# Down-projection weights of two experts in one 128-partition tile

## What was changed

The down weights of a pair of experts are one tile of 128 partitions by three blocks of 512 columns: the first 128 inner rows of the even expert, then a block that holds the last 64 inner rows of the even expert on partitions 0 to 63 and the last 64 of the odd one on partitions 64 to 127, then the first 128 rows of the odd expert. One transfer brings a pair (it was one for each expert), and it has a semaphore of its own, so the split of the gate/up weights no longer waits for the down weights. The split works on half a pair of 128 x 768 at a time, one expert earlier in the loop than before, in three buffers. The hidden rows are transposed in windows of 128 and 64 columns (for odd experts the inner columns are rolled by 64 on the host), and the down product takes three matmuls over 128 rows and three over 64.

```diff
-        dn = [sb(f"down{i}", [IC, 2, T]) for i in range(NB)]
+        dn = [sb(f"down{i}", [P, 3 * T]) for i in range(ND)]
...
-        dn_hi, dn_lo = ([sb(f"down_{part}{i}", [IC, 2, T], F32R) for i in range(NW)] for part in ("hi", "lo"))
+        dn_hi, dn_lo = ([sb(f"down_{part}{i}", [P, 3 * T], F32R) for i in range(ND)] for part in ("hi", "lo"))
...
-                if k:
-                    w.wait_ge(dn_lo_ok, e_ - NB + 1)
-                e.dma_start(dn[i][:, :, :], a["down"][e_]).then_inc(weights_of[i], 16)
+                if e_ % 2 == 0:
+                    pair = e_ // 2
+                    if pair >= ND:
+                        w.wait_ge(dn_lo_ok, 2 * (pair - ND) + 2)
+                    e.dma_start(dn[pair % ND][:, :], a["down"][pair]).then_inc(down_of[pair % ND], 16)
...
-                w.wait_ge(dn_lo_ok, min(e_ + 4, NEXP))
+                w.wait_ge(dn_lo_ok, min(e_ + 5, NEXP))
...
-                for n in range(2):
-                    m = e.transpose(bk[0:IC, n * P:(n + 1) * P], hid[u % 2][:, n * IC:(n + 1) * IC], ident[:, :])
+                windows = ((P, 2 * P), (0, P)) if u // 2 % 2 else ((0, P), (P, INNER))
+                for lo, hi in windows:
+                    m = e.transpose(bk[0:hi - lo, lo // P * P:lo // P * P + P], hid[u % 2][:, lo:hi], ident[:, :])
...
-                w.wait_ge(dn_lo_ok, e_ + 1)
-                for c in range(2):
-                    e.matmul(bk[:, :], ht_hi[u % 2][:, c, :], dn_hi[nw][:, c, :], start=c == 0, stop=False)
-                    e.matmul(bk[:, :], ht_hi[u % 2][:, c, :], dn_lo[nw][:, c, :], start=False, stop=False)
-                    m = e.matmul(bk[:, :], ht_lo[u % 2][:, c, :], dn_hi[nw][:, c, :], start=False, stop=c == 1)
+                w.wait_ge(dn_lo_ok, 2 * pair + 2)
+                e.matmul(bk[:, :], ht_hi[u % 2][:, odd, :], hi[:, first], start=True, stop=False)
+                e.matmul(bk[:, :], ht_hi[u % 2][:, odd, :], lo[:, first], start=False, stop=False)
+                e.matmul(bk[:, :], ht_lo[u % 2][:, odd, :], hi[:, first], start=False, stop=False)
+                h_hi, h_lo = ht_hi[u % 2][at:at + IR, 1 - odd, :], ht_lo[u % 2][at:at + IR, 1 - odd, :]
+                e.matmul(bk[:, :], h_hi, hi[at:at + IR, rest], start=False, stop=False)
+                e.matmul(bk[:, :], h_hi, lo[at:at + IR, rest], start=False, stop=False)
+                m = e.matmul(bk[:, :], h_lo, hi[at:at + IR, rest], start=False, stop=True)
...
-                w.wait_ge(weights_of[i], 32 * (e_ // NB + 1))
+                w.wait_ge(weights_of[i], 16 * (e_ // NB + 1))
...
-                e.tensor_copy(dn_hi[nw][:, :, :], dn[i][:, :, :]).then_inc(dn_hi_ok, 1)
...
+                e.tensor_copy(dn_hi[i][:, cols], dn[i][:, cols]).then_inc(dn_hi_ok, 1)
...
-                if t % 2 == 0 and 0 <= (t + 4) // 2 < NEXP:
-                    split_down((t + 4) // 2)
-                if t % 2 and 0 <= (t + 3) // 2 < NEXP:
-                    down_rest((t + 3) // 2)
+                if t % 2 == 0 and (t + 6) // 2 < NEXP:
+                    split_down((t + 6) // 2)
+                if t % 2 and (t + 5) // 2 < NEXP:
+                    down_rest((t + 5) // 2)
```

More of the change, by code:

```diff
@@ L147, in build @@
     INNER = dims["INNER"]
-    IC = INNER // 2
+    IR = INNER - P
     ROW = T + 1 + NEXP
@@ L161, in build @@
     NI = 6
+    ND = 3
     BC = NHEAD * C
@@ L262, in build @@
         weights_of = [sem(f"expert_weights_in{i}") for i in range(NB)]
+        down_of = [sem(f"down_pair_in{i}") for i in range(ND)]
         rows_of = [sem(f"expert_rows_in{i}") for i in range(NB)]
@@ L375, in build @@
         gu = [sb(f"gate_up{i}", [P, C, 2 * INNER]) for i in range(NB)]
-        dn = [sb(f"down{i}", [IC, 2, T]) for i in range(NB)]
+        dn = [sb(f"down{i}", [P, 3 * T]) for i in range(ND)]
         xe = [sb(f"x_slots{i}", [P, 2, ROW]) for i in range(NB)]
         gu_hi, gu_lo = ([sb(f"gate_up_{part}{i}", [P, C, 2 * INNER], F32R) for i in range(NW)] for part in ("hi", "lo"))
-        dn_hi, dn_lo = ([sb(f"down_{part}{i}", [IC, 2, T], F32R) for i in range(NW)] for part in ("hi", "lo"))
+        dn_hi, dn_lo = ([sb(f"down_{part}{i}", [P, 3 * T], F32R) for i in range(ND)] for part in ("hi", "lo"))
         xt_hi, xt_lo = ([sb(f"x_slots_t_{part}{i}", [P, C, P], F32R) for i in range(3)] for part in ("hi", "lo"))
         act_g = [sb(f"silu{i}", [P, INNER]) for i in range(2)]
-        hid = [sb(f"hidden{i}", [P, INNER]) for i in range(2)]
-        ht_hi, ht_lo = ([sb(f"hidden_t_{part}{i}", [IC, 2, P], F32R) for i in range(2)] for part in ("hi", "lo"))
+        hid = [sb(f"hidden{i}", [P, 2 * P]) for i in range(2)]
+        ht_hi, ht_lo = ([sb(f"hidden_t_{part}{i}", [P, 2, P], F32R) for i in range(2)] for part in ("hi", "lo"))
         ye = [sb(f"y_slots{i}", [P, 2, T]) for i in range(NY)]
@@ L810, in down @@
                 e_ = u // 2
-                nw = e_ % NW
+                pair, odd = divmod(e_, 2)
+                at = odd * IR
+                hi, lo = dn_hi[pair % ND], dn_lo[pair % ND]
+                first = slice(odd * 2 * T, odd * 2 * T + T)
+                rest = slice(T, 2 * T)
                 bk = psum[6 + u % 2]
@@ L1019, in turn_hidden @@
                     w.wait_ge(full[6 + u % 2], full_a[6 + u % 2] + u // 2)
-                e.copy(ht_hi[u % 2][:, :, :], psum[4 + u % 2][0:IC, 0:2 * P].rearrange("p (n q) -> p n q", n=2)).then_inc(
+                e.copy(ht_hi[u % 2][:, :, :], psum[4 + u % 2][:, 0:2 * P].rearrange("p (n q) -> p n q", n=2)).then_inc(
                     ht_hi_ok, 1)
@@ L1325, in up @@
                     w.wait_ge(full[4 + u % 2], full_a[4 + u % 2] + u // 2)
-                e.tensor_tensor(hid[u % 2][:, :], psum[2 + u % 2][:, INNER:2 * INNER], act_g[u % 2][:, :],
+                at = u // 2 % 2 * IR
+                e.tensor_tensor(hid[u % 2][:, at:at + INNER], psum[2 + u % 2][:, INNER:2 * INNER], act_g[u % 2][:, :],
                                 ALU.mult).then_inc(free[2 + u % 2], 1)
@@ L1332, in turn_hidden @@
                     w.wait_ge(full[6 + u % 2], full_a[6 + u % 2] + u // 2)
-                e.tensor_tensor(ht_lo[u % 2][:, :, :], psum[4 + u % 2][0:IC, 0:2 * P].rearrange("p (n q) -> p n q", n=2),
+                e.tensor_tensor(ht_lo[u % 2][:, :, :], psum[4 + u % 2][:, 0:2 * P].rearrange("p (n q) -> p n q", n=2),
                                 ht_hi[u % 2][:, :, :].bitcast(F32), ALU.subtract).then_inc(free[4 + u % 2], 1)
@@ L1341, in gate_up_rest, with split_down, down_rest @@
                                 ALU.subtract).then_inc(gu_lo_ok, 1)
[L1343 to L1347, removed]
-                    w.wait_ge(full[6 + u % 2], full_a[6 + u % 2] + u // 2 + 1)
-                    w.wait_ge(dn_lo_ok, e_ - NW + 1)
-                e.tensor_copy(dn_hi[nw][:, :, :], dn[i][:, :, :]).then_inc(dn_hi_ok, 1)
[L1352 to L1355, removed]
+            def split_down(part):
+                pair, cols = part // 2, slice(part % 2 * 3 * T // 2, (part % 2 + 1) * 3 * T // 2)
+                i = pair % ND
+                w.wait_ge(down_of[i], 16 * (pair // ND + 1))
+                if pair >= ND:
+                    u = 4 * (pair - ND) + 3
+                    w.wait_ge(full[6 + u % 2], full_a[6 + u % 2] + u // 2 + 1)
+                    w.wait_ge(dn_lo_ok, part - 2 * ND + 1)
+                e.tensor_copy(dn_hi[i][:, cols], dn[i][:, cols]).then_inc(dn_hi_ok, 1)
+            def down_rest(part):
+                pair, cols = part // 2, slice(part % 2 * 3 * T // 2, (part % 2 + 1) * 3 * T // 2)
+                i = pair % ND
+                w.wait_ge(dn_hi_ok, part + 1)
+                e.tensor_tensor(dn_lo[i][:, cols], dn[i][:, cols], dn_hi[i][:, cols].bitcast(F32),
                                 ALU.subtract).then_inc(dn_lo_ok, 1)
@@ L1527 @@
     gate_up = np.concatenate([n(L1_ffn_gate_proj), n(L1_ffn_up_proj)], axis=2)
+    odd_order = np.roll(np.arange(INNER), INNER - P)
+    gate_up[1::2] = gate_up[1::2][:, :, np.concatenate([odd_order, INNER + odd_order])]
     gate_up = gate_up.reshape(NEXP, D // P, P, 2 * INNER).transpose(0, 2, 1, 3)
-    down = n(L1_ffn_down_proj).reshape(NEXP, 2, INNER // 2, D).transpose(0, 2, 1, 3)
+    down = n(L1_ffn_down_proj)
+    down = np.concatenate([down[0::2, :P], np.concatenate([down[0::2, P:], down[1::2, P:]], axis=1), down[1::2, :P]], axis=2)
     arrays = {
```

## The computation

```python
probs = jax.nn.softmax(logits.astype(jnp.float32), axis=-1)
topw, topi = jax.lax.top_k(probs, TOPK)                  # 8 of 64 experts
xe = jnp.zeros((E, CAP, d), x.dtype).at[se, pos].set(xf[tok], mode='drop')
h = jax.nn.silu(jnp.einsum('ecd,edi->eci', xe, gate_proj)) * jnp.einsum('ecd,edi->eci', xe, up_proj)
ye = jnp.einsum('eci,eid->ecd', h, down_proj)            # i = 192, d = 512
contrib = jnp.where(valid[:, None], ye[se, posc], 0.0) * flat_w[order][:, None]
out = jnp.zeros((m, d), x.dtype).at[tok].add(contrib)
```

## Baseline

| | before |
|---|---|
| median of 3 runs | 1827.08 us (1819.81 to 1835.28) |
| the profiled execution | 1839.78 us, its span 1838.0 us |
| granted TensorE clock, mean over the span | 0.937 |
| busy, share of the span | PE 88%, weight loads 56%, VectorE 66%, ScalarE 52%, GpSimd 42% |
| DMA | 311.91 MB, 148337 packets, mean 170 GB/s |

### One profiled run, no edit

How to read it: one execution, slowest core, us unless ns; L and a number is a source line. 1 busy time by engine, 2 the same in 40 slices (tenths; PEclk the granted TensorE clock), 3 DMA queues, 4 the chain that set the end, 5 groups by cost and what they waited for, 6 DMA issues and landing times. The chain is left out here.

```text
span 1838.0 us, 25073 instructions
## 1 busy us (share of the span) xinstructions
PE 1609.1 (88%) x8144; PEld 1037.4 (56%) x8144; DVE 1208.1 (66%) x2738; ACT 962.6 (52%) x1938; POOL 779.0 (42%) x825
## 2 busy tenths in 40 slices
PE   5799999989989999999999988419999999999994
PEld 2454455444444454454444443219988888888883
DVE  2477778677767867767777766217766666666662
ACT  3355766565655655655665634216555545555552
POOL 4122236345445455455455445552333333333333
PEclk8889999999999999999999989659999999999997
DMA  9957655353453353352342240048999999999995
GB/s 324 296 164 232 224 141 153 117 168 123 127 176 108 126 176 96 96 160 81 86 135 68 56 105 23 16 149 251 261 255 258 242 246 266 232 257 261 240 228 68
DMA packets 148337, 311.91 MB, mean 170 GB/s; under 512 B 27674, under 2 KB 37786, under 8 KB 148208
## 3 DMA queue, kind: packets, MB, share of 16 engines
q1 hardware_dynamic: 109296, 238.89, 42.3%
q0 software_dynamic: 38912, 71.43, 18.5%
HBM read 141.25 MB, written 155.91 MB: 162 GB/s over the span
## 5 line engine op out<-in xcount | busy, mean ns | idle before, releaser
L1192 DVE TENSOR_REDUCE max_col<-bank 128x1 f32<-128x512 f32 x512 | 340.7, 683 | 172.5 <-PE bank L677 156.8
L956 ACT ACTIVATE p_t<-bank 128x512 f32<-128x512 f32 x512 | 294.1, 596 | 212.5 <-PE bank L686 189.8
L1503 POOL DMA_INDIRECT out_rows<-y_slots,row_ids x128 | 203.2, 1587 | 401.1 <-issue 364.9
L1462 POOL DMA_INDIRECT slot_rows<-row,slot_i x256 | 255.1, 996 | 77.7 <-issue 76.9
L686 PE MATMUL bank<-q_stack,k_stack 98*128 98x512 f32 x512 | 278.1, 545 | 5.9 <-ACT p_t L956 4.1
L1450 POOL TENSOR_TENSOR p_sum<-p_t 128x512 f32<-128x512 f32 x128 | 168.3, 1321 | 210.9 <-ACT p_t L956 209.1
L677 PE MATMUL bank<-k_stack,q_stack 96*128 96x512 f32 x512 | 213.8, 419 | 4.7 <-DVE max_col L1192 4.4
L1319 DVE TENSOR_TENSOR x_slots_t_lo<-bank,x_slots_t_hi 128x512 fp32r<-128x512 f32 x128 | 88.0, 687 | 192.7 <-ACT x_slots_t_hi L1008 180.5
L795 PE MATMUL bank<-gate_up_hi,x_slots_t_hi 128*128 128x384 f32 x512 | 187.0, 365 | 28.2 <-DVE x_slots_t_lo L1319 27.8
L686 PEld LDWEIGHTS bank<-q_stack,k_stack 98*128 98x128 f32 x512 | 98.4, 193 | 192.4 <-issue 166.0
L1028 ACT ACTIVATE y_slots<-bank,x_slots 128x512 f32<-128x512 f32 x128 | 88.4, 691 | 200.8 <-DMA out_rows<-y_slots,row_ids 166.1
(11 more groups left out here) (178 smaller groups left out, 3098.2 us busy)
## 6 DMA issues: line engine op xcount, KB each, us to landing
gate_up<-in_gate_up SPq DMA_DIRECT2D x64, 768.0 KB
slot_rows<-row SPq DMA_DIRECT2D x64, 577.0 KB, 8.5
x_slots<-slot_rows SPq DMA_DIRECT2D x64, 577.0 KB
k_stack<-prob SPq DMA_DIRECT2D x192, 128.0 KB, 3.8
down<-in_down SPq DMA_DIRECT2D x64, 384.0 KB
q_stack<-x_t SPq DMA_DIRECT2D x128, 128.0 KB
x<-in_x SPq DMA_DIRECT2D x16, 512.0 KB, 3.6
ctx<-in_ctx SPq DMA_DIRECT2D x16, 512.0 KB, 4.0
```

Source lines behind the costliest of these rows:

```text
L956: e.activation(p_t[step % 2][:, h, :], psum[n % 2][:, :], ACT.Exp, scale=SCALE).then_inc(free[n % 2], 1)
L1192: e.tensor_reduce(max_col[quad % 2][:, h, c:c + 1], psum[2 + n % 2][:, :], X, ALU.max, negate=True).then_inc(free[2 + n % 2], 1)
L1462: e.indirect_dma_start(out=slots_dram, in_=rows[b % 2][:, k, :], in_offset=None, out_offset=bass.IndirectOffsetOnAxis(ap=slot_i[b % 2][:, ...
L1503: e.indirect_dma_start(out=out, out_offset=bass.IndirectOffsetOnAxis(ap=row_ids[e_ % NI][:, q, :].bitcast(U32), axis=0), in_=ye[e_ % NY][: ...
```

## Timing with the edit

Run time stayed within half a per cent, up by 0.44%.

| | before | after |
|---|---|---|
| median | 1830.67 us (42 runs) | 1837.81 us (42 runs, 1828.14 to 1853.41) |
| ratio | | 1.0044, 95% interval 1.0028 to 1.006 |
| the profiled execution, its span | 1839.78, 1838.0 us | 1825.65, 1823.8 us |
| first transpose of slots to the end of the span | 603.5 us | 602.5 us |

The changed kernel is 0.44% slower, some 8 us. The profiled execution of after was the shortest of all its executions, that of before one of its longer ones, so the two spans stand in the wrong order. The stretch before the loop, which has the same instructions in both, makes that difference: the first transpose starts at 1234.5 us in one and at 1221.4 us in the other. The two loops are equally long, though TensorE waits in one and not in the other.

The account below looks back on a forecast made before the run. The prediction took the adds of the results to the output to bound the expert loop. It counted next to nothing for VectorE's shorter passes and 5 us for lighter DMA: 1827 less 5, 1822 us, between 1804 and 1836.

Parts of the forecast that it names:

- What bounds the loop: Expert loop: the chain of adds to the output takes 7.8 us and more of each expert's 9.1 us.
- The transfers: Down-weight loads: same bytes, some 1,500 packets fewer; a DMA share 1% lighter would end the loop 5 us earlier.
- strongest way to the other side: Pair's 768 KB burst lands on an add: 0.5 us more per landing, 32 us, 1859 us; slower by over 1% 0.12.
- keeps its six down matmuls: TensorE in the expert loop: six down matmuls of 512 columns and two transposes stay; no cost was counted.
- The gain: Expert loop: 5 us if the DMA share became 1% lighter; next to nothing from VectorE's 30 us less work.

Follow-up runs that it names:

- the second profile of before: The kernel before, unchanged, run and profiled once more: 1805.74 us (one run).

## Looking back

### Why the prediction was wrong

The main cause of the slowdown is that the down weights of two experts come as one transfer of 768 KB with every second expert, a burst that holds up the adds to the output. With that transfer split into two of 384 KB, one for each expert, and all else of the change kept, the kernel took 0.9995 of the time before (0.9963 to 1.0027), where the changed kernel beside it took 1.0115 (1.0076 to 1.0154): 1802.7 against 1823.0 us. The reverse confirms it: the old kernel with nothing changed but the time of issue, two experts' down weights (two transfers) together, took 1.0226. A second price came on top: down matmuls that go from 128 rows to 64 and back slow TensorE. With neither, in the new layout, the kernel took 0.9884.

**What bounds the loop: right.** The prediction had the adds to the output set the pace, each expert's being issued when those of the one before have landed. In the traces of the old and of the changed kernel each expert's first add starts about 1.1 us after the last packet of the adds before it, in 63 of 63 cases, with its rows long ready. Splitting one load transfer changed the time by more than 1% without touching a compute engine's work; making TensorE slower in the old kernel, by 64-row matmuls in its second half, left the time where it was (0.9985, 0.9948 to 1.0022).

**The transfers: the step that failed.** The prediction counted bytes and packets ("the bytes of the down weights stay", fewer packets, "the loop would end 5 us earlier") and not when the packets are in the way. The burst is bad even at equal bytes, because the gain and the loss are unequal. From an expert's second add to the next expert's first one it takes 8.4 us behind the burst and 6.2 us in the expert without down weights (medians over the loop), against 6.9 and 7.2 us with the transfer split; the shortest such gap in any of these kernels was 5.4 us. What the burst costs one expert, the other does not win back: the mean gap is 7.44 us with the burst and 7.17 us without, 17 us over 63 gaps, where the times differ by 20 us. In the old kernel with the two experts' weights together, and in a profile without, it is 7.84 and 7.23 us, which makes 38 us, as the times do. The prediction named this as its strongest way to the other side, with 0.5 us for each expert and 32 us; it left it out of its sum, and it gave slower by over 1% only 0.12. The outcome, +0.44% over 42 runs, lies 2 us above the range.

In the Trainium skill, "DMA: Bandwidth & Descriptors", section "Rules for kernel authors", the rule for the largest bandwidth is 128 partitions and at least 1 MiB in one DMA. By it one transfer of 768 KB comes nearer to the largest bandwidth than two of 384 KB. For the time of this kernel the runs show the opposite, 1823.0 against 1802.7 us: the landing of another queue's adds counts here, and the two transfers are an expert apart.

**TensorE "keeps its six down matmuls": an unpriced step.** The count stayed, the price did not. Each change between 128 and 64 rows costs 0.19 us; with six changes for a unit (128 slots of an expert) instead of two the unit went from 4.50 to 5.27 us. Two changes make a unit 0.37 us longer, 47 us over 128 units. In the first profile of the changed kernel nearly all of it was hidden: TensorE's waits behind the adds went from 27.8 to 0.5 us over the loop, and its clock was granted at 1.00 (2.4 GHz) from 1340 to 1500 us where it had been 0.98 with pauses (2.4 GHz with short stretches at 1.2 GHz). With the transfers split it does cost time: 128-row matmuls, the hidden rows padded with zeros, instead of 64-row ones brought the ratio from 0.9995 to 0.9884. The way is not shown: in both of these kernels, too, every first add waits for the landing before it, and the mean step of an expert falls from 9.15 to 8.93 us.
The Trainium skill, "TensorEngine Tiling (Array Packing)", section "Key Properties", says that changing the tiling mode drains TensorE. The traces agree, if matmuls on 64 rows are another mode than those on 128, which they do not show: the weight loads idle 0.36 us at each change, and matmuls that start 0.23 us apart start 0.43 us apart.

**The gain: right in kind, much too small.** The prediction gave the 128-partition layout 5 us, for a DMA share that it supposed 1% lighter. Without the burst and without the 64-row matmuls the new layout, the splits and their new place are worth 1.16% (0.9884), some 18 us by the medians. The load queue took 54.5% of the DMA engines instead of 60.3% for the same bytes (3.6 of these points in the down tile's own packets), and the adds landed in 5.4 instead of 6.2 us. How much of the gain is due to this, and how much to VectorE's shorter and earlier splits (0.39 us less for each expert in the first profile), was not tried apart.

So the change holds a gain of over 1% and two prices, about 1.1% for the row changes and 1.2% for the burst. The first is partly hidden behind the second: while the burst was there, padding to 128 rows measured 1.0033 where the changed kernel later measured 1.0115, so 0.8%. That the whole came to 1.0044 in the first comparison and to 1.0115 in the later one stays unexplained. The profiles differ in the same sense: the mean gap between the adds was 7.21 us in the first, of an unusually short execution, and 7.44 us in the second.

### What to carry to other kernels

Where one DMA chain sets the pace and bulk loads fill the rest, spread the loads evenly over its steps: the same bytes at once for two steps took 1.2% longer here than with each step's own transfer. Before cutting a contraction into pieces of 128 and 64 rows, count the changes of the row count on TensorE; padding the short piece with zeros to 128 rows removed that price. When a profile shows a new full engine, test it alone in the old kernel before blaming it: here the old kernel took the same time with it. Then test it again when the main cause is gone: there it cost 1.1%.

### What was not expected of the hardware

- The old weight tile on 96 partitions loads more slowly for its bytes than the new one on 128: by the packet records of the loop (1300 to 1740 us), the old tile's packets of 4096 bytes took 222 ns in the mean (18.4 bytes/ns), the new one's of 3072 bytes in the kernel with two transfers and 128-row matmuls 126 ns (24.4 bytes/ns), although they are smaller. Partitions and packet size changed together and were not tried apart.
- A change of the row count costs 0.19 us in both directions; 96 rows beside 128-row transposes cost nothing (units of 4.13 us, 4.14 with 128 rows throughout).
- The stretch before the loop, with the same instructions, ended between 1191 and 1234 us in the profiles of this study: 1206 us in the second profile of before, 1234.5 us in the first. The longer ones have more time with TensorE's clock granted at 1.2 GHz (132 us of it in the shortest, 185 us in the longest); whether this is the cause is not shown.
